# A graph network on one core: the start columns of eight sums are loaded into registers together, without a run-time check

**Profile.** One profiled execution on the slowest core, in us unless ns is written; L12 is line 12 of the kernel. 1 busy time (PEld: TensorE's weight loads), 2 busy tenths in 40 slices (PEclk: granted clock), 3 DMA queues, 4 the chain that ended last, 5 costly groups with the idle time before them and its releaser, 6 DMA issues.

```text
span 6938.6 us, 138589 instructions
## 1 busy us (share of the span) xinstructions
PE 5436.5 (78%) x39109; PEld 4901.2 (71%) x39109; DVE 3248.1 (47%) x8891; ACT 3661.7 (53%) x8878; POOL 2715.2 (39%) x2759
## 2 busy tenths in 40 slices
PE   4555558888888888888978777777768888888887
PEld 2333348777787777777867666767758888888886
DVE  8999974444344444444434333333423334333343
ACT  1111126666565566666646666666654555555554
POOL 0000016555454555555535444344424333333332
PEclk8666669999999899999989888898978777777776
DMA  1111134444443444444443333333333223222221
GB/s 57 40 42 39 40 80 125 127 133 126 123 133 100 133 128 126 127 128 128 123 113 108 94 95 93 94 100 95 95 79 88 80 78 84 76 77 77 81 76 27
DMA packets 697447, 652.93 MB, mean 94 GB/s; under 512 B 114828, under 2 KB 601325, under 8 KB 696589
## 3 DMA queue, kind: packets, MB, share of 16 engines
q1 hardware_dynamic: 552237, 359.05, 17.7%
q0 software_dynamic: 87104, 178.43, 10.5%
q10 hardware_dynamic: 57312, 105.99, 4.9%
HBM read 533.29 MB, written 113.07 MB: 93 GB/s over the span
## 4 chain that ended last, share of the span: by engine, by line
PE 58%; issue 12%; DVE 10%; ACT 10%; DVEq 6%; ACTq 1%; DMA 1%; SPq 0%; POOL 0%; POOLq 0%
PE banks L1471 17%; PE banks L1442 10%; PE banks L1297 7%; PE banks L1481 7%; PE banks L1493 5%; PE banks L1452 5%; ACT t_sb L801 5%; DVEq L1163 4%; PE banks L1459 3%; DVE prod L942 2%; ACT L701 1%; PE banks L1388 1%; DVE sums L1168 1%; PE banks L1366 1%; DMA hq<-h 1%
## 5 line engine op out<-in xcount | busy, mean ns | idle before, releaser
L591 POOL DMA_INDIRECT gathered<-table,rows_now x2720 | 2688.5, 988 | 3335.9 <-PE banks L1493 2208.8
L1471 PE MATMUL banks<-code_hot,t_sb 128*128 128x128 f32 x8704 | 1427.0, 315 | 697.7 <-ACT t_sb L801 485.1
L1471 PEld LDWEIGHTS banks<-code_hot,t_sb 128*128 128x128 f32 x8704 | 1226.4, 218 | 780.1 <-ACT t_sb L801 542.7
L811 ACT ACTIVATE g_sb<-banks 128x512 f32<-128x512 f32 x1088 | 1161.7, 1069 | 368.4 <-PE banks L1442 366.7
L1442 PE MATMUL banks<-src_hot,hq 98*128 98x128 f32 x8704 | 1315.5, 301 | 35.8 <-DMA hq<-h 32.2
L1168 DVE TENSOR_TENSOR sums<-sums,banks 128x16 f32 x2176 | 373.8, 172 | 2030.6 <-DVE sums L1168 1093.4
L1442 PEld LDWEIGHTS banks<-src_hot,hq 98*128 98x128 f32 x8704 | 1206.7, 215 | 44.2 <-DMA hq<-h 36.4
L801 ACT ACTIVATE t_sb<-banks,slots 128x128 f32<-128x128 f32 x3264 | 928.9, 368 | 269.3 <-PE banks L1452 109.3
L820 ACT ACTIVATE acc_sb<-banks 128x256 f32<-128x256 f32 x1088 | 417.3, 384 | 918.2 <-PE banks L1471 918.0
L1452 PE MATMUL banks<-ident,g_sb 128*128 128x128 f32 x4352 | 758.4, 304 | 80.2 <-issue 75.6
L1493 PE MATMUL banks<-spill_hot,gathered 128*128 128x64 f32 x5440 | 791.0, 280 | 2.5 <-DVE sums L1159 1.1
(11 more groups left out here) (160 smaller groups left out, 3972.9 us busy)
## 6 DMA issues: line engine op xcount, KB each, us to landing
hq<-h SPq DMA_DIRECT2D x1088, 196.0 KB
src_line<-cell_src SPq DMA_DIRECT2D x272, 392.0 KB
table<-rows_out ACTq DMA_DIRECT2D x192, 392.0 KB
gathered<-table,rows_now POOLq DMA_INDIRECT x2720, 3.1
table<-rows_out ACTq DMA_DIRECT2D x64, 245.0 KB
h<-hrow ACTq DMA_DIRECT2D x192, 49.0 KB
res<-h SPq DMA_DIRECT2D x128, 49.0 KB
slots<-cell_slots SPq DMA_DIRECT2D x68, 64.0 KB
```

What stands on the lines that cost most here:

```text
L591: nc.gpsimd.indirect_dma_start(gathered[:, s, :], None, tables[layer % 2][0:NPAD * R0, :], bass.IndirectOffsetOnAxis(ap=rows_now[par][:, k ...
L811: nc.scalar.activation(to[:, u // 8, 4 * (u % 8):4 * (u % 8) + 4, :, :], g_ps[u % 2].rearrange("p (k g s) -> p k g s", k=4, s=C), ACT.Copy ...
L1471: last = nc.tensor.matmul(acc[:, at:at + CODES], t_sb[u % 2][:, a, :], code_hot[u % 2][:, a, :], start=(a % 2 == 0), stop=(a % 2 == 1))
```

**Timings so far.**

| | before |
|---|---|
| time, median of 3 (us) | 6920.85 (6920.81 to 6935.15) |
| time of the profiled execution (us) | 6941.69 |
| its span (us) | 6938.6 |
| busy PE / PEld / DVE / ACT / POOL (us) | 5436.5 / 4901.2 / 3248.1 / 3661.7 / 2715.2 |

**Computes.**

```python
def _rgcn_layer(h, W, src, dst, rel, norm, activation):      # 8 relations, three times
    t = jnp.einsum('nd,rdo->rno', h, W)
    msg = t[rel, src] * norm
    agg = jax.ops.segment_sum(msg, dst, num_segments=N_NODES)
...
x = _layernorm(x + _L0_gnn_ref(...), axis=-1)
# in _L1_gnn_ref, 5 relations
h_all = jnp.einsum('ni,rio->rno', x, weight)
msg = h_all[rel, src]
gate_all = x @ gate_weight.T
score = jax.nn.sigmoid(gate_all[src, rel] + gate_bias[rel, 0])
msg = score[:, None] * msg
h = jax.nn.relu(jax.ops.segment_sum(msg, dst, num_segments=n_nodes) + bias)
...
x = _layernorm(x + _L1_gnn_ref(...), axis=-1)
```

**Modification.**

`first_nodes` brings the start columns of up to eight neighbouring groups into registers of VectorE with one call, without the run-time check of their bounds. It is called once in four steps, at their start, for the eight groups that are added in them. `add_group` is given its register and no longer loads; `add_spill` is given the fifth of the eight where its window starts with that group, and otherwise loads one place itself, unchecked. In step 0 of a batch the wait for the slots and the gated layer's `type_hot` now follow the load and the spill's add.

```diff
@@ -1151,48 +1151,64 @@
                 dve.drain()
                 nc.vector.tensor_reduce(z_one[u % 2][:, :], z_own[u % 2][:, :, :], AX.X, ALU.add).then_inc(z_ready, 1)
 
-            def add_spill(layer, i, k, count):
-                start = dve.value_load(base_row[0:1, bass.ds(i * BG + SUPER * k, 1)], min_val=0, max_val=N_NODES - 1)
+            def first_nodes(i, g, groups):
+
+                _, starts = nc.values_load_multi_w_load_instructions(
+                    base_row[0:1, bass.ds(i * BG + g, groups)], engines=[mybir.EngineType.DVE],
+                    min_val=0, max_val=N_NODES - 1,
+                    skip_runtime_bounds_check_because="it is a node number that the edges name as their target")
+                return starts
+
+            def add_spill(layer, i, k, count, start):
                 dve.wait_ge(spill_summed, batch(layer, i) * PB + PT * (k + 1))
                 wait(dve, added, count)
                 at = sums[:, bass.ds(start, SWIN)]
                 nc.vector.tensor_tensor(at, at, window_of(layer, k)[:, 0:SWIN], ALU.add).then_inc(added, 1)
 
-            def add_group(layer, i, g, count):
-                o = g // 8
-                start = dve.value_load(base_row[0:1, bass.ds(i * BG + g, 1)], min_val=0, max_val=N_NODES - 1)
+            def add_group(layer, i, g, count, start):
                 if g % 8 == 0:
-                    dve.wait_ge(w_done, batch(layer, i) * 4 + (o + 1))
+                    dve.wait_ge(w_done, batch(layer, i) * 4 + (g // 8 + 1))
                 wait(dve, added, count)
                 at = sums[:, bass.ds(start, WIN)]
                 nc.vector.tensor_tensor(at, at, w_ps[:, g % 8 * WIN:(g % 8 + 1) * WIN], ALU.add).then_inc(added, 1)
 
-            def add_before(layer, i, u):
+            def add_before(layer, i, u, starts):
 
                 if u >= 2:
-                    add_spill(layer, i, u // 2 - 1, adds_before(layer, i, u))
+                    k = u // 2 - 1
+                    start = starts[4] if u % 4 == 0 else first_nodes(i, SUPER * k, 1)[0]
+                    add_spill(layer, i, k, adds_before(layer, i, u), start)
                 elif not (isinstance(i, int) and i == 0):
-                    add_spill(layer, i - 1, SB - 1, adds_before(layer, i, u))
-
-            def add_groups(layer, i, u):
+                    add_spill(layer, i - 1, SB - 1, adds_before(layer, i, u), starts[4])
+
+            def add_groups(layer, i, u, starts):
 
                 count = adds_before(layer, i, u) + (1 if u % 2 == 0 else 0)
-                for a in range(4 if u % 4 < 2 else 0):
+                for a in range(4 if u % 4 < 2 and starts else 0):
                     if u >= 4:
-                        add_group(layer, i, u // 4 * 8 - 8 + u % 4 * 4 + a, count + a)
-                    elif not (isinstance(i, int) and i == 0):
-                        add_group(layer, i - 1, 24 + u * 4 + a, count + a)
+                        add_group(layer, i, u // 4 * 8 - 8 + u % 4 * 4 + a, count + a, starts[u % 4 * 4 + a])
+                    else:
+                        add_group(layer, i - 1, 24 + u * 4 + a, count + a, starts[u * 4 + a])
+
+            def last_starts(i, u):
+
+                if u >= 4:
+                    return first_nodes(i, u // 4 * 8 - 8, 8)
+                return None if isinstance(i, int) and i == 0 else first_nodes(i - 1, 24, 8)
 
             def body(layer, i, half, par, final, last, then_last):
-                dve.wait_ge(slots_loaded[par], aux_uses(layer, i, half, par) * 16 + 16)
-                if layer == GATED:
-                    nc.vector.tensor_tensor(type_hot[:, :, :], slots[par][:, 1, :].unsqueeze(2).to_broadcast([P, 2 * BG, R1]),
-                                            iota_f[:, 0:R1].unsqueeze(1).to_broadcast([P, 2 * BG, R1]), ALU.is_equal
-                                            ).then_inc(type_hot_ready, 1)
-                    dve.wait_ge(type_hot_ready, i + 1)
                 for u in range(STEPS):
+                    if u % 4 == 0:
+                        starts = last_starts(i, u)
                     if u % 2 == 0:
-                        add_before(layer, i, u)
+                        add_before(layer, i, u, starts)
+                    if u == 0:
+                        dve.wait_ge(slots_loaded[par], aux_uses(layer, i, half, par) * 16 + 16)
+                        if layer == GATED:
+                            nc.vector.tensor_tensor(type_hot[:, :, :], slots[par][:, 1, :].unsqueeze(2).to_broadcast([P, 2 * BG, R1]),
+                                                    iota_f[:, 0:R1].unsqueeze(1).to_broadcast([P, 2 * BG, R1]), ALU.is_equal
+                                                    ).then_inc(type_hot_ready, 1)
+                            dve.wait_ge(type_hot_ready, i + 1)
                     find_codes(layer, i, par, u)
                     if not last:
                         find_next(layer, i + 1, u, then_last)
@@ -1203,7 +1219,7 @@
                         find_spills(layer, i + 1, 1 - par, 0)
                     elif u % 2 == 1 and u < STEPS - 1:
                         find_spills(layer, i, par, u // 2 + 1)
-                    add_groups(layer, i, u)
+                    add_groups(layer, i, u, starts)
                     if final:
                         fin(layer, quad_block(i - 2, u // 4), u % 4)
 
@@ -1223,9 +1239,10 @@
                 body(layer, 15, 7, 1, True, False, True)
                 body(layer, 16, 8, 0, True, True, False)
                 count = adds_before(layer, BATCHES, 0)
-                add_spill(layer, BATCHES - 1, SB - 1, count)
+                starts = first_nodes(BATCHES - 1, 24, 8)
+                add_spill(layer, BATCHES - 1, SB - 1, count, starts[4])
                 for g in range(24, BG):
-                    add_group(layer, BATCHES - 1, g, count + g - 23)
+                    add_group(layer, BATCHES - 1, g, count + g - 23, starts[g - 24])
                 for j in range(4):
                     for stage in range(4):
                         fin(layer, quad_block(STEPS - 1, j), stage)
```

**After the run.** New time over old: 0.9161, so faster.

| | before | changed |
|---|---|---|
| time, median of 4 (us) | 6923.19 (6920.81 to 6935.15) | 6345.64 (6322.32 to 6364.41) |
| ratio to before, 95% interval | | 0.9161 [0.9128, 0.9194] |
| time and span of the profiled execution (us) | 6941.69, 6938.6 | 6342.61, 6340.8 |
| granted PE clock over the span | 0.843 | 0.860 |

The kernel became 8.4% faster, 577.6 us by the medians.

What follows compares the result with a forecast made beforehand. The prediction took TensorE as busiest but held up by VectorE's late loads, checks and adds; its waits were to return 590 us together, 6921 - 590 = 6331, say 6330 us, 8 times in 10 between 6130 and 6530 us.

Steps and rivals of the forecast that it cites:

- What a load costs: On VectorE's sequencer: load 0.30 us, register work 0.19 us; eight adds lose about 3.9 us, one load of eight returns some 3.5.
- The codes in the first two layers: TensorE's third-step wait for VectorE's one-hot matrix, 212 us in 140 instances: nearly all comes back, 200 us.
- The normed rows in the third layer: TensorE's wait for these rows, 152 us in 64 instances of at most 3.0 us: should mostly go, 130 us.
- The turned tiles: TensorE's wait, 485 us, mostly in the last two layers: VectorE's adds are part of the chain, so 260 us comes back.
- The clock: Last layers' granted clock, 0.86 and 0.76: fewer pauses may raise it and give more; no size given.
- The strongest case for a slower kernel: Eight registers don't fit, places are reloaded at 2176 adds, 0.30 us each: about 7080 us; chance of slower 0.03.

**Why the total came out as predicted, and why one term of it did not.**

**The cause of the gain.** VectorE was late, and TensorE waited for it in two places; both waits went. In the changed kernel TensorE's wait for the one-hot codes at the third step of each four fell from 212.5 us to nothing, and its wait for the normed rows in the third layer from 151.6 to 7.8 us: together 356 of the 373 us of idle time that the four layers lost. The other 227 of the 600 us that the layers saved are busy time of the same products; the layers spent 414 us less at half clock, which is worth about 207 of them. With nothing but the pause at the third step put back, by extra work of VectorE in the first two layers, the kernel took 6714.4 us instead of 6346.2; in these two layers TensorE had 251 us more of idle and 123 us more of busy time, and the time at half clock rose from 112.6 to 341.3 us. That shows that the clock follows the pauses and not the register loads.

**What a load costs: right in direction, too small.** The prediction took 0.30 us for the load and 0.19 for the check away from each add. Adds were 0.92 us apart before and are 0.30 us apart now, so eight of them come 5.0 us closer together, where the prediction had 3.9. With single loads and no check they were 0.64 us apart, so the check was 0.28 us and the load 0.34 us: the assertion and the gaps between the sequencer's instructions belong to both. One load of eight places took 0.60 us against 0.31 us for one, where the prediction had taken it as equal. Neither slip mattered, since VectorE now has its codes ready 2.9 us before TensorE wants them.

**The codes in the first two layers, 200 us: right.** These pauses were about 1.5 us long and VectorE gained more than that, so all of them went: 201.7 us of idle time in the two layers, where 199.6 of the 212.5 us of this wait lay. The prediction had no term for the clock, and 84 us of busy time came on top.

**The normed rows in the third layer, 130 us: right.** 144 us were got back, and the layer's busy time fell by another 104 us.

**The turned tiles, 260 of 485 us: wrong, this is the step that failed.** The prediction read from ScalarE's wait for the gates (516 us) that VectorE's adds were a good part of the chain that ends in TensorE's wait for the turned tiles. But ScalarE waits for the gates in the gated layer alone, and 178 of the 485 us lay in the third layer, where that wait does not occur. TensorE's wait stayed at 485.8 us with adds three times as dense (178.1 before and 194.5 after in the third layer, 217.3 and 197.4 in the gated one); ScalarE's own table loads were the end of a third of it. In the changed kernel's third layer, ScalarE's timeline and TensorE's products behind it:

```profile
4215.73 0.38 ACT L820 ACTIVATE acc_sb<-banks 128x256 f32<-128x256 f32 x1 [0.51 <-PE banks L1488]
...
4216.13 1.28 ACT L721 ACT_TABLE_LOAD   x1
...
4217.42 0.29 ACT L721 ACTIVATE std<-mean_var,eps_col 98x1 f32<-98x1 f32 x1
4217.62 1.12 ACT L801 ACTIVATE t_sb<-banks,slots 128x128 f32<-128x128 f32 x4
...
4218.80 1.16 PE L1488 MATMUL banks<-code_hot,t_sb 128*128 128x128 f32 x8 [1.33 <-ACT t_sb L801]
```

TensorE waits 1.33 us, as long as the load of the table (1.28 us) that stands ahead of the copies. With the square root replaced so that the table isn't changed for it (15 table loads instead of 257), the wait fell by 162 us to 323.9, 112 us of that in the third layer, and the kernel to 6172.8 us; what ends the other two thirds was not tested. The Trainium skill (ScalarE: Activation LUTs, What ACT_TABLE_LOAD costs) puts a load at about 1283 ns, and the trace agrees with 1.28 us; the drain of about 1380 ns that it adds to each switch doesn't show here, as the load starts 0.02 us behind the copy ahead of it and the square root 0.01 us after the load.

**The clock: named, but outside the sum.** The prediction said that fewer pauses might raise the granted clock of the last two layers and give more. TensorE's busy time fell by 227 us, almost what the failed term was short of, so the total of 6330 us came out by luck, by two misses that cancelled (6345.6 measured). The prediction was half right on the layers: the third went from 0.87 to 0.91, the gated one, the slowest, only from 0.76 to 0.77, and 84 of the 227 us came from the first two. The Trainium skill (TensorE: Matmul & The Clock Gate, What's actually happening) names two states of the array's clock, 1.2 and 2.4 GHz, with none between; the trace agrees, its clock record has the shares 0.5 and 1.0 alone, so a mean of 0.87 is a mix of both.

**The rivals.** The strongest case for a slower kernel, places that go back to memory and are loaded again at each add, did not come about: 544 loads stand in the trace and none with an add. The word unchecked is not where the gain lies: with the check put back on the load of eight, 2448 checks in all, the kernel took 6311.3 us, no more than without it. Either part alone is nearly enough: unchecked loads, one for each add, gave 6417.9 us, about 515 of the 577 us. That the wait for the slots moved behind the load and the spill's add was not tested by itself; the kernel with unchecked single loads reached its 515 us without it.

**What to carry to other kernels.**

A sequencer's register loads and checks are not counted as busy, so look for them in the gaps between the small instructions of an engine that seems half idle, and ask how late that engine is at the one hand-over that the busiest engine waits for; once the lateness was gone, 2448 checks more cost this kernel nothing. A wait whose last releaser is engine A and whose earlier chain runs through engine B should be put down to B only after A's own work in that chain (here a table load of 1.28 us) has been subtracted. And where the granted clock is below 1, a pause taken from TensorE can return more than its length in one layer and next to nothing in another, so sum the layers apart and give the clock a term of its own.

**What was not expected of the hardware.**

A load of eight registers took 0.60 us and a load of one 0.31 us, so each further register cost about 0.04 us. Pauses of TensorE of 1.9 us, 136 of them, cost 251 us in idle time and 123 us more in products at half clock. In the gated layer, 49 us less of idle time went with 47 us more of busy time when the square root's table loads were taken out, in the slowest of four executions; and the same layer ran 32 to 36 us faster with the check put back, at a granted clock of 0.80 instead of 0.77, which none of the runs explains.
